# The last unit's queries: selected by TensorE and copied by ScalarE, or moved by sixteen transfers within SBUF

**Profile.** The page is one execution under the profiler, slowest core; times in us unless marked ns, Lnnn a source line. Parts: engine busy times, 40 slices in busy tenths (PEclk is TensorE's granted clock), DMA queues, the critical chain, the costliest instruction groups (busy, mean ns, idle before and its releaser), DMA issues.

```text
span 110.5 us, 2391 instructions
## 1 busy us (share of the span) xinstructions
PE 103.4 (94%) x821; PEld 85.2 (77%) x821; DVE 79.7 (72%) x279; ACT 72.3 (65%) x153; POOL 31.3 (28%) x43
## 2 busy tenths in 40 slices
PE   5867999979999999999999999999999999999991
PEld 2424756647666667657689999999999999999990
DVE  5888699789377795766996738979998566673331
ACT  1346999739899497687887665655656565656530
POOL 5346890097849440050203233202000000000000
DMA  1887897230660150320000000000000100000001
GB/s 38 238 278 168 190 312 287 79 113 6 193 190 3 42 156 1 118 75 0 6 0 0 3 6 0 0 0 0 6 0 8 42 0 6 0 0 0 0 6 47
DMA packets 9065, 7.23 MB, mean 65 GB/s; under 512 B 1038, under 2 KB 7358, under 8 KB 9054
## 3 DMA queue, kind: packets, MB, share of 16 engines
q1 hardware_dynamic: 7982, 6.48, 18.6%
q0 software_dynamic: 128, 0.14, 2.1%
q10 hardware_dynamic: 944, 0.46, 1.4%
HBM read 6.72 MB, written 0.26 MB: 63 GB/s over the span
## 4 chain that ended last, share of the span: by engine, by line
PE 77%; DMA 8%; ACT 6%; SPq 4%; DVE 2%; issue 1%
PE bank L585 24%; PE bank L497 7%; PE bank L570 7%; PE bank L494 7%; PE bank L571 7%; PE bank L572 7%; PE bank L513 6%; DMA KA<-minus_ones 5%; PE bank L454 5%; DMA QA<-nmaxT 2%; PE bank L704 2%; ACT KA L733 2%; PE bank L433 1%; ACT QA L733 1%; DVE junk L900 1%; ACT L812 1%
## 5 line engine op out<-in xcount | busy, mean ns | idle before, releaser
L812 ACT ACTIVATE PT<-bank,cols 128x256 f32<-128x256 f32 x64 | 30.1, 475 | 18.9 <-PE bank L572 18.9
L585 PE MATMUL bank<-w_sb,PT 128*128 128x128 f32 x240 | 36.4, 274 | 0.0
L585 PEld LDWEIGHTS bank<-w_sb,PT 128*128 128x128 f32 x240 | 31.8, 190 | 0.0
L900 DVE CUSTOM_DVE_ANT_0 junk<-bank,maskb 128x512 bf16<-128x512 f32 x32 | 21.7, 690 | 6.0 <-PE bank L454 5.8
L570 PE MATMUL bank<-xe_part,w_part 128*128 128x256 f32 x64 | 23.2, 363 | 0.1
L763 ACT ACTIVATE PT<-bank 128x512 f32<-128x512 f32 x32 | 18.0, 596 | 4.3 <-PE bank L497 3.7
L571 PE MATMUL bank<-xe_part,w_part 128*128 128x256 f32 x64 | 18.1, 282 | 0.0
L572 PE MATMUL bank<-xe_part,w_part 128*128 128x256 f32 x64 | 18.0, 281 | 0.0
L497 PE MATMUL bank<-QA,KA 66*128 66x256 f32 x64 | 17.7, 371 | 0.0
L1043 DVE SCALAR_TENSOR_TENSOR acc<-bank,wexp,acc 128x128 f32<-128x128 f32 x30 | 9.2, 346 | 10.4 <-PE bank L585 9.5
L454 PE MATMUL bank<-KA,QA 66*128 66x512 f32 x32 | 13.5, 432 | 1.7 <-DVE mx L900 0.9
(11 more groups left out here) (138 smaller groups left out, 136.4 us busy)
## 6 DMA issues: line engine op xcount, KB each, us to landing
w_sb<-in_L_ffn_W_dram SPq DMA_DIRECT2D x16, 256.0 KB, 5.4
adj_sb<-in_adj_dram SPq DMA_DIRECT2D x2, 512.0 KB, 5.7
adj_sb<-in_L_ffn_b_dram SPq DMA_DIRECT2D x1, 512.0 KB, 4.6
hn_sb<-in_L_gnn_h_neigh_dram ACTq DMA_DIRECT2D x1, 256.0 KB, 3.9
x_sb<-in_x_dram SPq DMA_DIRECT2D x1, 128.0 KB, 3.1
x_sb<-in_x_dram ACTq DMA_DIRECT2D x1, 128.0 KB, 3.8
out_dram<-acc SPq DMA_DIRECT2D x1, 128.0 KB, 2.3
out_dram<-acc SPq DMA_DIRECT2D x2, 64.0 KB, 1.5
```

The source lines that it names most:

```text
L585: last = pe.matmul(bank[S_BANK[m % 2]][:, t * P:(t + 1) * P], hid[:, n % NH_RING, t * P:(t + 1) * P], w2_sb[:, e, c, :], start=(m == 0 and ...
L812: act.activation(hid[:, n % NH_RING, :], bank[X_BANK[(NU * NX_U + n) % len(X_BANK)]][:, 0:TOK], ACT.Gelu, bias=cols[:, C_B1 + n % HALF_E:C ...
L900: dve.tensor_tensor_reduce(out=junk[:, n % 2, :], in0=bank[S_BANK[n % 2]][:], in1=maskb[:, unit[u][0] * HT + t, :], scale=1.0, scalar=-3e3 ...
```

**Timings so far.**

- time, median of 3: 113.52 us (112.6 to 116.39)
- the profiled execution: 112.3 us
- its span: 110.5 us
- TensorE matmuls busy: 103.4 us (94%)
- VectorE busy: 79.7 us (72%)
- ScalarE busy: 72.3 us (65%)
- copies of queries into `QA`, ScalarE: 16 of 375 ns, 6.0 us
- chain that ended last, TensorE's share: 77%
- transfer of maxima into `QA`: five, 610 to 627 ns of SyncE's queue each
- granted TensorE clock: 1.00

**Reference program.**

```python
q = (layernorm(x) @ Wq.T + bq).reshape(512, 8, 16)
msg = h_neigh[None] + E[adj]
k = (msg @ Wk.T + bk).reshape(512, 512, 8, 16)
v = (msg @ Wv.T + bv).reshape(512, 512, 8, 16)
scores = einsum('bhd,bnhd->bhn', q, k) / sqrt(16)
scores = where(adj == 0, -1e9, scores)
attn = where(adj == 0, 0, softmax(scores))
x = x + einsum('bhn,bnhd->bhd', attn, v).reshape(512, 128) @ Wo.T + bo
...
h = gelu(layernorm(x) @ W1[e] + b1[e]); y[e] = h @ W2[e] + b2[e]
x = x + sum of w[e] * y[e] over the two experts with the largest logits
```

**Modification.** The picks of unit 3's queries (half 1, heads 4 to 7) are gone, with their matmuls and ScalarE's copies. For each of the four heads SyncE issues four transfers from `q_part` into `QA`, of 16 partitions and 256 elements (16 KB) each: heads 4 and 5 behind the second maxima of unit 0, heads 6 and 7 behind the maxima of unit 1, in both places ahead of the W2 loads of that unit, and in the second ahead of the load of `b2` too. The scores of unit 3 wait for all sixteen.

```diff
+        moved_in = sem("moved_in")
...
-        picks += [(2, pair) for pair in range(H // 2)]
+        picks += [(2, pair) for pair in range(G // 2)]
...
-        pick_at = {2: H, 4: H + 1, 6: H + 2, 8: H + 3}
+        pick_at = {2: H, 4: H + 1}
+        MOVED_AFTER_MAXIMA = {1: range(G, G + 2), 2: range(G + 2, H)}
...
                 sp.dma_start(QA[MAXROW:MAXROW + PARTS, G * g + a:G * g + b, half * TOK:(half + 1) * TOK].bitcast(F32),
                              nmaxT[0:PARTS * (b - a), m, :]).then_inc(nmax_in if m else nmax_in_first, 16)
+                for h in MOVED_AFTER_MAXIMA.get(m, ()):
+                    sp.wait_ge(qhi_ready, 2)
+                    sp.wait_ge(qpart_ready, 2)
+                    for rows_at in range(2 * PARTS):
+                        sp.dma_start(QA[DH * rows_at:DH * (rows_at + 1), h, TOK:T].bitcast(F32),
+                                     q_part[DH * h:DH * (h + 1), rows_at // 2, TOK:T].bitcast(F32)).then_inc(moved_in, 16)
...
-                    last_pick = max(picks.index((1 + half, pair)), picks.index((0, pair)))
-                    pe.wait_ge(heads_ready, evacuated(last_pick, j % 2))
+                    if u < NU - 1:
+                        last_pick = max(picks.index((1 + half, pair)), picks.index((0, pair)))
+                        pe.wait_ge(heads_ready, evacuated(last_pick, j % 2))
+                    else:
+                        pe.wait_ge(moved_in, 16 * 2 * PARTS * G)
```

**Effect.** The kernel now needs 1.5% more time.

The changed kernel took 114.45 us (median of 4, 114.25 to 114.81) against 113.6 us for the kernel before, which spread from 112.6 to 116.39 us. The ratio is 1.0148, with a 95% interval of 1.0097 to 1.0200: about 1.5% slower. Some executions of a kernel are a few per cent longer than the rest, and the ratio compares the fast ones alone, so it is not the quotient of the two medians. Applied to the 113.52 us before, that is 115.2 us. The profiled execution took 114.25 us, its span 112.4 us against 110.5 us.

What follows compares the result with a forecast made beforehand. TensorE was taken to bound the kernel from 25 us on. The last queries' landing ends it 36.0 - 34.1 = 1.9 us later, perhaps 0.2 us hidden; the stated sum was +1.8 us, giving 115.3 us, from 113.0 to 118.2.

Steps and rivals of the forecast that it cites:

- Slower, inside 2%, at 115.3 us: Whole kernel: 1.8 us longer, at 115.3 us; chances 0.55 within 2%, 0.41 slower by over 2%, 0.04 faster by over 2%.
- 1.9 us less 0.2: Kernel end: about 1.9 us later by the last queries, less perhaps 0.2 us hidden where TensorE waited for ScalarE anyway.
- The picks are worth 0.48 us: TensorE: two picks of two matmuls are removed, 0.24 us a pair, saving 0.48 us in all.
- ScalarE's four copies don't set the end: ScalarE: it loses four copies of 0.375 us, but doesn't set the kernel's end.
- An issue costs 0.65 us: SyncE's queue: each of sixteen transfers takes 0.61 us of issue, 0.65 us with the gap.
- The prediction's other side: SyncE's queue: at 0.40 us an issue the last lands near 33 us, nothing waits, kernel 113.0 us; no separate chance given.
- issues of 0.8 us: SyncE's queue: dearer issues, 0.8 us each, would end the kernel at about 119 us; no separate chance given.
- The last queries land near 36.0 us: Sixteenth transfer: the last eight are issued from 28.8 to 34.0 us, and the last queries land near 36.0 us.
- The 2.7 us: Landing time taken from the first maxima: issued at 16.11 us, they released TensorE just before 18.80, 2.7 us from issue.
- The score's wait is the whole loss: Last unit's first score: TensorE, there near 33.7 us, waits some 2.3 us; the kernel ends about 1.9 us later.
- the delay of unit 1's maxima: SyncE's queue: unit 1's maxima go out after 28.2 us, before at 26.53, behind 512 KB; its transposed scores may wait.

**Why the prediction was right, and what it missed.**

The main cause of the outcome is the number of transfers issued one after another on SyncE's queue. Each takes about 0.63 us of it with its gap, sixteen took 10.3 us, and the work they replaced is worth about 0.3%. With the sixteen transfers added to the kernel before and read by nobody, the kernel took 1.0162 times as long; with the same bytes in four transfers at the same place it took 1.0006 times as long, and with the sixteen behind the loads in place of ahead of them 0.9989 times. So that part of the cost is the queue's time and what waits behind it, not the bytes or the transfers' own work. Where the transfers are used, the last unit's first score also waits for the sixteenth, until 35.45 us in place of 34.14. With the sixteen used but issued behind the loads, the traced execution waits for no maxima of unit 1 or 2, only for the sixteenth, and the kernel took 1.0443 times as long, of which that wait explains about 2%.

- **Slower, inside 2%, at 115.3 us.** That held: the ratio was 1.0148, which makes 115.2 us of the time before. The forecast's own terms, 1.9 us less 0.2, make 1.7 and not 1.8 us.
- **The picks are worth 0.48 us.** Leaving them and their copies out, with nothing in their place, measured 0.9972 (0.9936 to 1.0009), or 0.3 us of 113; 0.48 us lies inside the interval, as does zero. That ScalarE's four copies don't set the end agrees with this.
- **An issue costs 0.65 us.** The issues took 0.589 us in the middle and 0.04 us between two, so 0.63 us. The first eight were issued from 21.84 to 27.21 (foretold 22.0 to 27.2) and the maxima of unit 1 at 28.43 (foretold 28.2). The prediction's other side, issues of 0.40 us, did not come. For issues of 0.8 us it named about 119 us; its own steps make that about 118. The Trainium skill, DMA: Bandwidth & Descriptors, under Issuing engines are not separate DMA queues, calls the time that the sequencer takes to start a transfer "usually small relative to the DMA itself". Here it is a third of the 1.8 us to landing, and sixteen in a row are not small.
- **The last queries land near 36.0 us.** The step was too long: they landed 1.84 us after the start of the issue, not 2.7, at 35.40. The 2.7 us came from a transfer issued while large loads were on their way. So the wait at the last unit's first score made it 1.3 us late in the profiled execution, not 1.9.
- **The score's wait is the whole loss.** This step failed: with nothing reading the transfers, so without that wait, the kernel still took 1.0162 times as long. The prediction named the delay of unit 1's maxima and gave it no price; where it shows in a trace TensorE stood 0.45 us for them. It did not see that of unit 2's: in the profiled execution b2 and two W2 loads went out 7.0 us later than before (34.20 against 27.18), the maxima of unit 2, 1.1 us late by the score's wait, were issued behind them at 37.34 and took 3.92 us to land, and TensorE started unit 2's transposed scores at 41.31 us in place of 39.41. The delay grew there from 1.3 to 1.9 us. So in that execution the sum came out right by luck: a landing time 0.6 us too long stood in for a wait of about that size that was not seen.
- **The two causes do not add up.** With the score's wait taken away (the transfers unused) the ratio was 1.0162. With the transfers used but behind the loads, it was 1.0443. Each alone makes the kernel slower by as much as both do, or more. TensorE meets one behind the other in a fixed order, so a later delay can cover an earlier one; that this is the reason was not shown. Whether issues are dear or cheap was the right thing to watch, but cheap issues would have had to clear both waits.

Not settled: where the sixteen unread transfers cost the rest of their 1.6%, since the traced execution, the fastest of its six, was only 0.6 us longer than before; why the changed kernel with its transfers behind the loads lost 4.4% where the traced wait explains about 2%; and what the wait for unit 2's maxima costs by itself, since moving two loads out of its way measured 1.0155 (1.0116 to 1.0194), no less than the change. Whether transfers into the queries' tile, which TensorE reads meanwhile, cost more than those into a spare tile was not tested by a run of its own. In the traced execution with them behind the loads, the matmuls of the transposed scores took 376 ns from 31.5 to 37 us, against 369 in the kernel before from 29.5 to 35. That four transfers which do fill the queries' tile would make the change pay was not measured.

**What to carry to other kernels.**

When matmuls and copies are to be replaced by transfers, count the issues, not the bytes: multiply them by the issue time that the trace shows on that queue, and compare that with the slack until the consumer and until everything else that the queue still has to issue. Then follow each thing that was pushed back to its own readers, above all small transfers on the critical path that now come behind large loads. A loss with two causes isn't cured by taking away one, so price each alone before giving either the blame.

**What the runs showed of the hardware.**

- The issue on SyncE's queue takes the same time for 64 KB over 64 partitions (1.19 us for two) as for 16 KB over 16 partitions (about 0.59 us each).
- One issue among sixteen took much longer than the others: 0.96 us in the changed kernel, 1.42 us with the transfers behind the loads, against 0.589 us in the middle. Minimum, median and maximum in ns of the issues in the latter:

```profile
L270 SPq DMA_DIRECT2D QA<-q_part x16: 530/589/1418, 23.2 to 35.7; - x16
```

- A transfer of 16 KB landed in 1.8 us in the middle, 2.5 at most in the changed kernel; with the same transfers issued behind the loads it was 2.3 and 4.2 us. The Trainium skill, DMA: Bandwidth & Descriptors, under Anatomy of one DMA, gives about 2.0 us of fixed cost for a transfer issued by GpSimd; SyncE's, from SBUF to SBUF, are a little below that here.
- A stretch of lower clock can be hidden: the profiled execution of the changed kernel ran from 25 to 29 us at 0.61 and still had the shortest span of its four (112.4 against 112.5 to 113.0 us), because TensorE would have stood waiting for the queue anyway.
- The landing of one small transfer moves from execution to execution. The first maxima are issued at 16.1 to 16.6 us in every trace here, by instructions that no edit touches, and TensorE started the first transposed score, which waits for them, between 18.62 and 20.02 us.
